# First tile: eight homes for a gate's sigmoids, a new engine order, the gate begun on the rounded half, fillers in pauses, gelus ahead of two checks

**Profiler page.** How to read it: one execution, slowest core, us unless ns; L and a number is a source line. 1 busy time by engine, 2 the same in 40 slices (tenths; PEclk the granted TensorE clock), 3 DMA queues, 4 the chain that set the end, 5 groups by cost and what they waited for, 6 DMA issues and landing times.

```text
span 1483.2 us, 28169 instructions
## 1 busy us (share of the span) xinstructions
PE 1472.3 (99%) x10336; PEld 1328.8 (90%) x10336; DVE 1204.8 (81%) x1548; ACT 1079.6 (73%) x1631; POOL 205.4 (14%) x175
## 2 busy tenths in 40 slices
PE   8999999999999999999999999999999999999999
PEld 7988898998989989899898989989899898998998
DVE  7797887868788687887878878788886878878655
ACT  7895776867768777686867868677587776868655
POOL 2314020110201102011030200202011020110200
PEclk9999999999999999999999999999999999999999
DMA  9977464655737467374564646556374573746653
GB/s 352 384 272 260 156 228 113 228 154 178 243 98 241 116 211 221 110 250 115 205 203 135 233 127 212 170 168 232 102 241 133 197 233 95 253 115 202 191 184 132
DMA packets 95070, 285.28 MB, mean 192 GB/s; under 512 B 9152, under 2 KB 33344, under 8 KB 93248
## 3 DMA queue, kind: packets, MB, share of 16 engines
q1 hardware_dynamic: 86880, 277.01, 55.2%
q0 software_dynamic: 8160, 7.87, 4.2%
HBM read 250.76 MB, written 33.03 MB: 191 GB/s over the span
## 4 chain that ended last, share of the span: by engine, by line
PE 91%; DMA 4%; DVE 2%; SPq 1%; issue 1%; POOL 0%; ACT 0%; DVEq 0%; POOLq 0%
PE acc L675 27%; PE acc L677 26%; PE att L568 10%; PE acc L650 7%; PE acc L649 7%; PE acc L701 4%; PE acc L703 4%; PE att L607 3%; DMA stage<-in_w_ffn 2%; PE att L547 2%; DMA scratch<-in_w_ffn 1%; PE att L650 1%; PE att L649 1%; DMA w_plain<-in_w_ffn 1%; DMA spare_slot<-scratch 1%
## 5 line engine op out<-in xcount | busy, mean ns | idle before, releaser
L675 PE MATMUL acc<-op_hi,ring 128*128 128x256 f32 x3360 | 810.9, 286 | 0.5 <-issue 0.5
L677 PE MATMUL acc<-op_lo,ring 128*128 128x256 f32 x3360 | 789.0, 278 | 0.0
L675 PEld LDWEIGHTS acc<-op_hi,ring 128*128 128x128 f32 x3360 | 632.1, 188 | 18.7 <-issue 17.6
L677 PEld LDWEIGHTS acc<-op_lo,ring 128*128 128x128 f32 x3360 | 631.1, 188 | 11.1 <-issue 10.0
L1673 DVE TENSOR_TENSOR op_lo<-blocks,op_hi 128x1024 fp32r<-128x1024 f32 (+2 forms) x271 | 340.3, 1271 | 94.9 <-ACT op_hi L1060 91.1
L1060 ACT ACTIVATE op_hi<-blocks 128x1024 fp32r<-128x1024 f32 (+2 forms) x263 | 283.7, 1091 | 82.3 <-DVE blocks L1668 74.9
L649 PE MATMUL acc<-x_hi,w_rnd 128*128 128x512 f32 x420 | 167.3, 398 | 0.0
L650 PE MATMUL acc<-x_lo,w_rnd 128*128 128x512 f32 x420 | 166.2, 396 | 0.0
L2095 POOL TENSOR_TENSOR v_sb<-mix_v,v_sb 128x1024 f32<-128x1024 f32 (+1 forms) x19 | 39.4, 2072 | 824.8 <-DVE r_sb L1600 817.9
L1100 ACT ACTIVATE blocks<-acc,vec 128x256 f32<-128x256 f32 x268 | 105.0, 475 | 61.4 <-PE acc L677 60.8
L1100 ACT ACTIVATE blocks<-parts,vec 128x256 f32<-128x256 f32 x240 | 102.3, 497 | 56.3 <-DVE parts L1730 48.0
(11 more groups left out here) (202 smaller groups left out, 2127.4 us busy)
## 6 DMA issues: line engine op xcount, KB each, us to landing
ring<-scratch SPq DMA_DIRECT2D x426, 512.0 KB, 4.2
scratch<-stage SPq DMA_DIRECT2D x11, 1024.0 KB, 12.1
stage<-in_w_ffn SPq DMA_DIRECT2D x10, 1024.0 KB, 10.1
x_in<-in_x SPq DMA_DIRECT2D x32, 256.0 KB, 4.7
out<-x_next SPq DMA_DIRECT2D x30, 256.0 KB, 5.0
out<-mix_v POOLq DMA_DIRECT2D x30, 256.0 KB, 4.2
scratch<-in_w_ffn SPq DMA_DIRECT2D x4, 1024.0 KB, 15.9
ring<-stage SPq DMA_DIRECT2D x7, 512.0 KB, 8.7
```

What stands on the lines that cost most here:

```text
L675: pe.matmul(out, act(w), act(op_hi[:, k, c, :]), start=(begins and c == 0 and m % 2 == 0), stop=False, skip_group_check=True)
L677: mm = pe.matmul(out, act(w), act(op_lo[:, k, c, :]), start=False, stop=(c == QC - 1), skip_group_check=True)
```

**Timings so far.**

| what | value |
|---|---|
| time, median of 3 (lowest to highest) | 1484.96 us (1484.20 to 1485.39) |
| the profiled execution: its time, its span | 1484.83 us, 1483.2 us |
| busy over the span: PE, DVE, ACT, POOL | 99%, 81%, 73%, 14% |
| chain that ended last: PE, DMA, DVE | 91%, 4%, 2% |
| fillers before the first transposes (17, each two matmul records) | 6.78 us |
| early's first transposes: their operand ready, their start | 7.83 us, 8.36 us |
| PE's first gate product, and first product of the part behind the second flag | 34.12 us, 53.16 us |
| DVE: products, rests and denominators of the early gate, first start to last end | 38.59 to 47.02 us |
| DVE in that stretch: its waits for sigmoids; for roundings | 0.50 before the first product, 0.21; 0.31, 0.31 us |
| DVE in that stretch: step from one instruction to the next | product 0.40, rest 0.68, the two of the denominator 1.4 us together |
| DVE: last block sum of the first set ends, the next scan's first instruction starts | 83.15 us, 84.20 us |
| PE: the transposes that end the first tile's attention start | 134.44 us |

**Computes.**

```python
# x: (2, 4096, 256); hidden size 1024; FFN weights ternary (-1, 0, 1) with a scale per output
def attention(x):                         # RWKV time mixing
    xk, xv, xr = (x * m + shift(x) * (1 - m) for m in (mix_k, mix_v, mix_r))
    k, v, r = xk @ W_k.T, xv @ W_v.T, sigmoid(xr @ W_r.T)
    wkv = scan over time with a running max p: exp(p - new_p), exp(u + k - new_p), numerator / denominator
    return (r * wkv) @ W_o.T
def ffn(x):
    h = silu(x @ w1.T * w1_s) * (x @ w2.T * w2_s)
    h = gelu(h @ h1.T * h1_s)
    h = gelu(h @ h2.T * h2_s)
    return h @ w3.T * w3_s
x = x + attention(layernorm(x))
x = x + ffn(layernorm(x))
```

**Patch.** Each of the eight sigmoids of a gate of the first tile gets a place of its own (two each in `fresh`, `mix_v`, `mix_k`, `v_sb`), so that silu no longer waits for the product that used the place before. ACT and DVE take four chunks, then a rounding, then two and two. The banks of the first gate are taken in another order, the wait of chunk 7 and that of the first plain row follow it. The gate multiplies all rounded halves of a chunk first, and starts when these are there; the rests follow. There are fillers (matmuls whose result is not used) in three more pauses of PE, and one less at the start (17, 1, 2 became 16, 5, 2, 1, 2; the third number is of wider ones). The gelus of the late sequence's first row stand ahead of two checks of weights on ACT.

```diff
@@ -32,7 +32,7 @@
 P = 128
 LN_EPS = 1e-5
 WKV_EPS = 1e-9
-WARM = (17, 1, 2)
+WARM = (16, 5, 2, 1, 2)
 CLAMP = 30.0
 LOWEST = float(np.finfo(np.float32).min)
 
@@ -249,11 +249,12 @@
         PLAIN_WEIGHTS = (A11, A12, A21, A22)
         PLAIN_OPERANDS = ((B11, T1), (B21, B22))
         PLAIN_BANKS = [((acc2, att), (acc0, acc1)), ((acc2, acc0), (acc2, acc0))]
-        GATE_BANKS = [[BANK[b] for b in order] for order in ((4, 5, 6, 7, 2, 3, 1, 6), (0, 1, 4, 5, 2, 3, 4, 5))]
+        GATE_BANKS = [[BANK[b] for b in order] for order in ((6, 7, 4, 5, 2, 3, 1, 6), (0, 1, 4, 5, 2, 3, 4, 5))]
         FIRST_BANKS = ([BANK[b] for b in (6, 7, 4, 5)], BANK[0:4])
         WO_BANKS = [[BANK[b] for b in pair] for pair in ((6, 7), (3, 1))]
         FLAG_BANK = [BANK[b] for b in (7, 0, 4, 4)]
         LAST_BLOCK = BANK[6][:, 0:D]
+        SILU_HOME = (fresh, mix_v, mix_k, v_sb)
         late = slice(SEG, 2 * SEG)
         x_step = mix_r[:, :, late]
         w_scaled = (x1_next[:, 0:2, :], fresh[:, :, late], x1_next[:, 2:4, :])
@@ -754,7 +755,7 @@
 
                 def gate_first(n, chunks=range(HC)):
                     s = FIRST[n]
-                    pe.wait_ge(s.dve_x2.sem, s.dve_x2.at(0))
+                    pe.wait_ge(s.act_x2.sem, s.act_x2.at(0))
                     for m in chunks:
                         bank = GATE_BANKS[n][m]
                         if n == 0 and m == 0:
@@ -764,16 +765,17 @@
                         if n == 1 and m == 2:
                             pe.wait_ge(act_g11.sem, act_g11.at(0, QC))
                         if n == 0 and m == 7:
-                            pe.wait_ge(PROD[0].sem, PROD[0].at(0, 3))
+                            pe.wait_ge(PROD[0].sem, PROD[0].at(0, 1))
                         if n == 1 and m >= 6:
                             pe.wait_ge(PROD[1].sem, PROD[1].at(0, m - 3))
-                        for j, w in enumerate((w1, w2)):
-                            out = bank[:, j * SEG:(j + 1) * SEG]
-                            for c in range(DC):
-                                pe.matmul(out, w[:, c, m * P:(m + 1) * P], act(x2_hi[:, c, s.cols]), start=(j == 0 and c == 0), stop=False,
-                                          skip_group_check=True)
-                                mm = pe.matmul(out, w[:, c, m * P:(m + 1) * P], act(x2_lo[:, c, s.cols]), start=False, stop=(c == DC - 1),
-                                               skip_group_check=True)
+                        for src in (x2_hi, x2_lo):
+                            if m == 0 and src is x2_lo:
+                                pe.wait_ge(s.dve_x2.sem, s.dve_x2.at(0))
+                            for j, w in enumerate((w1, w2)):
+                                for c in range(DC):
+                                    mm = pe.matmul(bank[:, j * SEG:(j + 1) * SEG], w[:, c, m * P:(m + 1) * P], act(src[:, c, s.cols]),
+                                                   start=(src is x2_hi and j == 0 and c == 0), stop=(src is x2_lo and c == DC - 1),
+                                                   skip_group_check=True)
                         GATE[n].add(mm)
 
                 def plain(l, s, block, halves=(0, 1)):
@@ -812,7 +814,7 @@
                 def begin_plain(l, s, row):
 
                     if l == 0:
-                        pe.wait_ge(PROD[s].sem, PROD[s].at(0, ((2, 8), (2, 6))[s][row]))
+                        pe.wait_ge(PROD[s].sem, PROD[s].at(0, ((4, 8), (2, 6))[s][row]))
                     elif s == 0:
                         used = (act_g11, act_g12)[row]
                         pe.wait_ge(used.sem, used.at(0, QC))
@@ -909,6 +911,7 @@
             project_late(1)
             pe.wait_ge(early_seq.act_kvr.sem, early_seq.act_kvr.at(0))
             keep_warm(WARM[2], w_k, BANK[5])
+            keep_warm(WARM[3], ident[:], BANK[5])
             project_out(early_seq, 0)
             project_late(2)
             pe.wait_ge(early_seq.act_x1.sem, early_seq.act_x1.at(0))
@@ -916,6 +919,7 @@
             pe.wait_ge(low_done, DONE[0])
             pe.matmul(FLAG_BANK[0][0:1, 0:CHECKS[0]], ones[:], low_sums[:, 0:CHECKS[0]], start=True, stop=True).then_inc(flag_sum, 1)
             transpose_x2(early_seq, 0)
+            keep_warm(WARM[4], ident[:], BANK[6])
             pe.wait_ge(flag_set, 2)
             general_h1 = pe.value_load(general[0:1, 0:1], min_val=0, max_val=1)
             with pe.If(general_h1 == 0):
@@ -1166,9 +1170,7 @@
 
             def silu_first(n, m):
                 act.wait_ge(GATE[n].sem, GATE[n].at(0, m + 1))
-                if m >= 2:
-                    act.wait_ge(PROD[n].sem, PROD[n].at(0, m - 1))
-                SILU[n].add(act.activation(fresh[:, m % 2, FIRST[n].cols], GATE_BANKS[n][m][:, 0:SEG], ACT.Silu, scale=s1[:, m:m + 1]))
+                SILU[n].add(act.activation(SILU_HOME[m // 2][:, m % 2, FIRST[n].cols], GATE_BANKS[n][m][:, 0:SEG], ACT.Silu, scale=s1[:, m:m + 1]))
 
             def hi_first(n, row, g):
                 act.wait_ge(PROD[n].sem, PROD[n].at(0, row * QC + 2 * g + 2))
@@ -1246,16 +1248,15 @@
             exp_r(late_seq, 0)
             exp(late_seq, 0, 2)
             exp(late_seq, 0, 3)
-            for m in range(3):
+            for m in range(4):
                 silu_first(0, m)
             hi_first(0, 0, 0)
-            silu_first(0, 3)
             silu_first(0, 4)
+            silu_first(0, 5)
             hi_first(0, 0, 1)
-            silu_first(0, 5)
             silu_first(0, 6)
+            silu_first(0, 7)
             hi_first(0, 1, 0)
-            silu_first(0, 7)
             hi_first(0, 1, 1)
             seed_x(late_seq, 0)
             check_block(2)
@@ -1281,9 +1282,9 @@
             hi_first(1, 1, 1)
             copy_x(WHOLE, 1)
             check_sum(0, 1)
+            gelu_plain(0, 0, 1)
             check_half(SLOTS)
             check_half(SLOTS - 1)
-            gelu_plain(0, 0, 1)
             copy_kvr(WHOLE, 1, [0, 1])
             for n in range(SLOTS - 2):
                 check_half(n)
@@ -1677,7 +1678,8 @@
 
                 dve.wait_ge(SILU[n].sem, SILU[n].at(0, m + 1))
                 PROD[n].add(dve.scalar_tensor_tensor(blocks8[:, PLAIN_OPERANDS[m // QC][n], m % QC, :], GATE_BANKS[n][m][:, SEG:2 * SEG],
-                                                     s2[:, m:m + 1], fresh[:, m % 2, FIRST[n].cols], ALU.mult, ALU.mult))
+                                                     s2[:, m:m + 1], SILU_HOME[m // 2][:, m % 2, FIRST[n].cols],
+                                                     ALU.mult, ALU.mult))
 
             def lo_plain(k, done, n):
 
@@ -1875,17 +1877,16 @@
             for c in range(DC):
                 recurrence(late_seq, 0, c)
             dve.wait_ge(ld_w, 16 * 2)
-            for m in range(3):
+            for m in range(4):
                 prod_first(0, m)
             lo_first(0, 0, 0)
-            prod_first(0, 3)
             prod_first(0, 4)
+            prod_first(0, 5)
             lo_first(0, 0, 1)
-            prod_first(0, 5)
             prod_first(0, 6)
-            lo_first(0, 1, 0)
             prod_first(0, 7)
             denominator(late_seq, 0)
+            lo_first(0, 1, 0)
             gated_denominator(late_seq, 0)
             lo_first(0, 1, 1)
             for c in range(DC):
```

**Outcome.** The kernel needs nearly the same time, 0.13% less.

The changed kernel took 1481.56 us (median of 20, 1481.10 to 1485.63) against 1484.28 us (median of 20, 1483.16 to 1486.06) for the kernel before: a ratio of 0.9987 with a 95% interval of 0.9981 to 0.9993. That is 1.9 us by the ratio and 2.7 us by the medians. Of the 12, whose spans are 1479.4 to 1480.1 us, none was profiled, so the profiles show how the slower executions of the change run.

A forecast was written before the change was run, and what follows sets the result against it. PE was taken to set the end behind 139 us, with DVE's chain limiting the first tile: 1.5 us from start and early gate plus 1.0 us from the gelus gives 2.5 us, so 1482.5 us, range 1481.1 to 1484.3 us.

The forecast's parts named there:

- Behind 139 us PE sets the end, and the first tile's gain counts once: Behind about 139 us PE is never idle; only what moves PE forward inside the first tile counts, once.
- The start moves by 0.4 us for one filler less: At the kernel's start, one filler less moves early's chain by 0.4 us; its operand is ready 0.5 us before its transposes.
- Fillers and the earlier start keep the clock up, about 2 us of PE: In the early gate, fillers and the earlier start keep up the clock that was 0.50, about 2 us of PE.
- DVE decides at the second flag, and PE goes on 1.5 us sooner: Early gate: DVE ends near 45.5 instead of 47.02 us; PE starts the next part about 1.5 us sooner, 0.4 included.
- All up to 83 us follows: Between the second flag and 83 us, everything moves forward with PE's start, about 1.5 us sooner.
- The copy of k moves to 80.4 us and DVE loses its wait of 1.1 us: Gelus (1.28 + 1.57 us) fill ACT's 2.37 us DMA wait; copy of k moves from 83.07, DVE's wait before the scan goes.
- PE allows 2.7 us, DVE 2.5 us, and the smaller counts: Up to the first tile's end, DVE gains 1.5 + 1.0 us, PE allows 1.5 + 1.2 us; the smaller moves the end.
- The end moves by 2.5 us: The kernel's end comes 2.5 us sooner, at 1482.5 us, or 0.17%.
- The alternative that the prediction named: If the flags or the DMA, with queues full until 80 us, hold the second part, the gain is nearer 1 us.
- The slower end that was feared: Five fillers at 8 us and two before the gate outlast pauses, delaying transposed chain and gate 0.5 us each: 1485.7 us.

The follow-up runs named there:

- the first profile of the change: The profiled execution of the whole change's first measurement against the kernel before: 1483.73 us, where the median of 20 was 1481.56 us, ratio 0.9987.
- the second set: The whole change run again, same code, beside the follow-up kernels and against the kernel before: 1482.09 us, ratio 0.9988 (0.9978 to 0.9997).

**Why the prediction was right.**

**The main cause of the measured outcome** is that the late sequence's gelus no longer stand behind two checks whose weights arrive by DMA at 78 to 80 us. That move alone, in the kernel before, took 1.26 us off the time (1483.13 against 1484.39 us, a ratio of 0.9991 with an interval of 0.9981 to 1.0000) and 1.28 us off the start of the tile's last transposes. With that move undone and all the rest of the change kept, the kernel took 1484.63 us, no less than the kernel before. The second cause is the faster gate, which gains only where that move is made as well: the whole change took 1482.09 us beside these, 1.0 us less than the gelus alone by the medians, and with the homes and orders of the old gate put back 1484.24 us. The intervals of all these ratios overlap (0.9978 to 0.9997 for the whole change), so the share of each is rough. It is clearer that the gate has a gain of its own where the copies of k were moved ahead of the checks too: 1481.32 us, and the last transposes 3.1 us earlier than before, 1.8 us earlier than with the gelus alone.

The prediction was 1482.5 us and a range of 1481.1 to 1484.3 us; the time was 1481.56 us. The forecast gain of 2.5 us was counted from 1484.96 us, the median of three runs; over 20 runs the kernel before took 1484.28 us, so 0.7 of the 3.4 us between 1484.96 and 1481.56 us are not the change's. The gain was 2.7 us by the medians and 1.9 us by the ratio, 0.9987. That the median came so near is in part luck: it lies at the edge of a group of 12 executions that gained 2.5 to 3.2 us, and the other 8, the profiled one among them, gained less or nothing. Step by step:

- *Behind 139 us PE sets the end, and the first tile's gain counts once.* Right. In eight profiles the span is 1348.4 to 1348.8 us longer than the start of the transposes that end the first tile's attention.
- *The start moves by 0.4 us for one filler less.* The size was right (transposes of the early sequence at 8.00 and 7.96 us instead of 8.36), the reason was not the whole of it. The 34 records of the 17 old fillers took 6.78 and 6.77 us in two profiles, and 5.99 us in the profile of the change with its old 17 fillers, where the transposes started at 7.78 us; the 32 records of the 16 new ones took 5.79 and 6.27 us in the two profiles of the change, and in the first PE then waited 0.47 us for the operand, ready at 7.94 us. So the fillers' pace shifts from one profile to another by more than one filler. The profile has the clock at 1.00 in all of this stretch, but from 6 to 7 us PE started 11 filler records in the first profile of the change and 7 in the second, of the same code. The Trainium skill, TensorE: Matmul & The Clock Gate, in Part 1 on the clock gate, states that the same kernel shows different counts of slow matmuls at its start from run to run; these records agree.
- *Fillers and the earlier start keep the clock up, about 2 us of PE.* The clock did stay at 1.00 where it had been 0.50. With the old fillers put back it stayed there too in the one profile, so the fillers were not needed in that execution; by the mean clock it held in 6 of 10 executions without them and in 25 of 30 with them, too few to tell. The earlier start was small in the first profile of the change: PE began the gate at 33.97 instead of 34.12 us, 0.7 us after the rounded half was ready at 33.27; in the second it began at 33.62 us.
- *DVE decides at the second flag, and PE goes on 1.5 us sooner.* Right: DVE's own work ended at 45.7 us (45.5 forecast) instead of 47.02, and PE went on 1.74 and 1.85 us sooner. With two homes for the sigmoids and the old orders of ACT and DVE put back this fell by 0.93 us. The other half was not taken apart.
- *All up to 83 us follows.* This did not hold in either profile of the change. In the first DVE waited 1.57 us for the second tile's input and ended its block sums only 0.9 us earlier. In the second it ended them 2.16 us earlier, but the scan did not follow them.
- *The copy of k moves to 80.4 us and DVE loses its wait of 1.1 us.* It moved to 82.05 and 81.04 us, and DVE waited 0.9 and 1.2 us. The sum took the landing of the check's block as the one seen before, 77.9 us; in the changed kernel it landed at 79.7 and 78.7 us. The block's DMA does not come sooner when the gate does, so in these two profiles the copy of k is bound by landing plus two checks (2.34 us). With the copy ahead of the checks as well the wait was gone.
- *PE allows 2.7 us, DVE 2.5 us, and the smaller counts.* That there are two limits, and close ones, was right. DVE's chain was the later one in both profiles of the change (PE stood still 0.88 and 1.11 us before the last transposes); with the copy of k ahead of the checks it was PE's work, with no idle time left. What the sum left out is that the checks also feed the third of the four flags that PE waits for: with the gelus put back behind them PE waited 2.46 us there, and the transposes came 2.9 us later than in the whole change.
- *The end moves by 2.5 us.* The two profiles of the change show 1.1 and 2.1 us at the transposes. By their times, 12 of 20 executions gained 2.5 us or more and 4 of the 10 of the second set; none of these was profiled, and that the DMAs landed in time in them is not shown. The alternative that the prediction named, that flags or DMA hold the second part where it is and only 1 us is left, is what the first profile shows.

The slower end that was feared, fillers that outlast their pauses, did not come: five fillers after the first transposes took 1.28 us of a pause of over 2 us, and the two before the gate 0.61 us, with 0.84 us of their pause left.

**What to carry to other kernels.**

An engine whose list waits for a DMA holds back all that stands behind that wait, so work that another engine's chain needs (here the gelus, and better still the copies of k) belongs ahead of checks and other work that only a late flag needs. Before a gain upstream is added to one downstream, look for a wait between them that ends by a transfer: what comes earlier on the engines did not make the transfer land earlier here, and the first gain ended as a longer wait (2.37 us became 4.90 us). If two instants keep a fixed distance in all profiles, as the scan and the transposes do (50 us), that does not show that the first sets the second: look at the idle time before the second and at what ended it. Here two chains were 0.2 us apart, and with the gelus behind the checks the distance was the same while another engine set the end. Where the times fall into groups, see to which group the profiled execution belongs before its waits are taken for the kernel's.

**What the runs showed of the hardware.**

The granted clock fell to 0.50 for about 3 us of the early gate in both profiles in which PE paused for 1.15 us before it, and did not fall behind a pause of 1.08 us without fillers. With the gelus behind the checks PE waited 2.46 us for the third flag, up to 92.4 us, and there the clock fell to 0.50 up to 95.5 us, though PE had been busy for 1.96 of the 2 us before 90 us:

```profile
92.00:94.00 2.00, 1.58 (x4) 0.93 (x5) 1.93 (x6) 2.00 (x7) 0.00 (x0) 0.51 0.99 408
```

The landing of a transfer varied as much as the effects that were studied: the same check's block in the same code came at 79.71 us and 78.70 us, and the input of the second tile was waited for 1.57 us and 0.40 us, with the DMA engines' busy share at 0.93 to 1.02 in every stretch from 40 to 80 us.
